# Attention and mixture of experts on one core: projection products over three PSUM banks, and five moves around them

**Trace summary.** How to read it: one execution, slowest core, us unless ns; L and a number is a source line. 1 busy time by engine, 2 the same in 40 slices (tenths; PEclk the granted TensorE clock), 3 DMA queues, 4 the chain that set the end, 5 groups by cost and what they waited for, 6 DMA issues and landing times.

```text
span 1435.1 us, 22100 instructions
## 1 busy us (share of the span) xinstructions
PE 1371.9 (96%) x7463; PEld 666.9 (46%) x7463; DVE 966.6 (67%) x2688; ACT 862.8 (60%) x2063; POOL 333.9 (23%) x301
## 2 busy tenths in 40 slices
PE   4999799999997999999999999999999999999987
PEld 2554345554443444444444444444444444444443
DVE  6678543333877697677777777777667777777674
ACT  4562344554765666666767666666666676666662
POOL 1155512335146443030303031120303030303000
PEclk9999899999999999999999999999999999999999
DMA  5885246653749785645465565645464546555546
GB/s 199 276 281 169 73 140 207 204 173 114 155 91 175 124 161 89 137 91 117 89 130 104 113 133 103 132 89 118 89 140 89 118 94 132 101 112 111 106 81 184
DMA packets 396095, 191.79 MB, mean 134 GB/s; under 512 B 337168, under 2 KB 353552, under 8 KB 395856
## 3 DMA queue, kind: packets, MB, share of 16 engines
q1 hardware_dynamic: 390304, 171.76, 53.1%
q0 software_dynamic: 5680, 18.62, 5.0%
HBM read 71.06 MB, written 35.39 MB: 74 GB/s over the span
## 4 chain that ended last, share of the span: by engine, by line
PE 72%; DVE 11%; DMA 3%; ACT 1%; issue 1%; POOL 1%; SPq 0%; DVEq 0%
PE outb L1224 22%; PE gen L1224 18%; PE sco L1224 18%; PE att L1224 12%; DVE high_half L1141 4%; DMA low_half<-low_half 2%; DVE acc L1172 1%; DVE low_half L1181 1%; DVE low_half L1159 1%; DVE low_half L1154 1%; PE sco L1253 1%; DVE negmax L1147 1%; PE att L1313 1%; POOL high_half L521 1%; ACT high_half L738 1%
## 5 line engine op out<-in xcount | busy, mean ns | idle before, releaser
L738 ACT ACTIVATE high_half<-high_half,negmax,score_scale 128x32 f32<-128x32 f32 (+15 forms) x512 | 307.9, 602 | 237.5 <-DVE negmax L1147 235.3
L1141 DVE CUSTOM_DVE_ANT_0 high_half<-sco,causal 128x32 f32<-128x32 f32 (+15 forms) x512 | 197.8, 438 | 272.2 <-PE sco L1224 272.1
L1224 PE MATMUL gen<-xt,high_half 128*128 128x512 f16 x1632 | 375.5, 380 | 0.0
L1224 PE MATMUL outb<-high_half,low_half 128*128 128x512 f16 x1536 | 352.5, 379 | 16.9 <-DVE acc L1172 16.7
L491 POOL TENSOR_SCALAR high_half<-high_half,cscale 128x512 f32<-128x512 f32 x64 | 100.7, 1574 | 704.4 <-ACT high_half L710 360.9
L766 ACT ACTIVATE low_half<-high_half,rinv 128x32 f16<-128x32 f32 (+15 forms) x512 | 224.1, 510 | 56.1 <-DVE rinv L1189 56.1
L1181 DVE SCALAR_TENSOR_TENSOR low_half<-high_half,rinv,low_half 128x32 f16<-128x32 f32 (+15 forms) x512 | 253.2, 555 | 1.9 <-ACT low_half L766 1.9
L1224 PEld LDWEIGHTS outb<-high_half,low_half 128*128 128x128 f16 x1536 | 147.5, 98 | 207.7 <-issue 23.3
L1224 PE MATMUL att<-low_half,high_half 128*128 128x512 f16 x960 | 230.7, 382 | 10.6 <-DMA low_half<-low_half 10.6
L1224 PEld LDWEIGHTS gen<-xt,high_half 128*128 128x128 f16 x1632 | 158.5, 98 | 174.9 <-issue 1.9
L1224 PE MATMUL sco<-high_half,low_half 128*128 128x32 f16 (+15 forms) x1536 | 200.3, 279 | 3.1 <-DVE rowmax L1141 3.1
(11 more groups left out here) (144 smaller groups left out, 1093.7 us busy)
## 6 DMA issues: line engine op xcount, KB each, us to landing
yrows<-high_half SPq DMA_DIRECT2D x39, 256.0 KB, 2.8
vrows<-high_half SPq DMA_DIRECT2D x32, 256.0 KB, 3.1
krows<-high_half SPq DMA_DIRECT2D x32, 256.0 KB, 2.4
high_half<-in_L_attn_w_q_dram SPq DMA_DIRECT2D x8, 1024.0 KB, 5.8
high_half<-krows SPq DMA_DIRECT2D x32, 256.0 KB, 3.2
high_half<-vrows SPq DMA_DIRECT2D x32, 256.0 KB, 3.5
high_half<-in_L_attn_w_o_dram SPq DMA_DIRECT2D x8, 1024.0 KB, 6.5
low_half<-in_L_ffn_W_e_dram SPq DMA_DIRECT2D x6, 1024.0 KB, 8.1
```

Source lines behind the costliest of these rows:

```text
L738: last = act.activation(row, row, ACT.Exp, bias=negmax[:, i, c:c + 1], scale=score_scale[:, (it // B) % 2:(it // B) % 2 + 1], accum_out=ro ...
L1141: ins = dve.tensor_tensor_reduce(pr[i][:, a:a + w], sco[SCORE_BANK[f % FILLS_IT]][:, at:at + w], causal[:, S - w:S], 1.0, LOWEST, ALU.add, ...
L1224: ins = pe.matmul(dst, stat(a), mov(b), start=(i == 0 and m == 0), stop=(i == n - 1 and m == len(PARTS) - 1))
```

**Timings so far.**

| what | value |
|---|---|
| three runs | median 1432.66 us (1432.15 to 1433.87) |
| the profiled execution | 1437.35 us, its span 1435.1 us |
| TensorE busy | 1371.9 us, 96% of the span |
| DVE, ACT, POOL busy | 966.6, 862.8, 333.9 us |

**Task.**

```python
xn = layernorm(x)
q = (xn @ w_q).reshape(B, S, 8, 4, 128)      # 8 key heads, 4 query heads each
k, v = xn @ w_k, xn @ w_v                    # (B, S, 8, 128)
scores = einsum('bqhgd,bkhd->bhgqk', q, k) * 128 ** -0.5     # causal mask, softmax
attn = einsum('bhgqk,bkhd->bqhgd', softmax(scores), v)
ffn = relu(einsum('bsd,edh->bseh', xn, W_e) + b_e)   # 8 experts, the 2 best by xn @ W_gate + b_gate
out = x + attn @ w_o + mean_of_2(ffn)
```

**Patch.**

1. `fill_q` and `fill_out` share three banks, `gen0`, `gen1` and `outb`, in turn. A fill now waits for what was read from the bank three fills ago: `fill_out` for a `q_low`, `fill_q` for an `add_out` of an earlier pass. The score banks are also taken strictly in turn.
2. `fill_hot` moves from f = 43 to f = 50, `fill_ranks` from 31 to 32, and the instructions around them by one fill or more.
3. POOL adds the expert rows in the order of the batches, each lot after the first iteration of the batch's own diagonal (iterations 0, 5, 10, 15); the fourth lot in two halves.
4. The last iteration takes its tiles in the order 2, 3, 1, 0.
5. The first half of the V weights is loaded in two transfers, the maximum of each taken by itself; POOL normalises all 16 tiles; the third to fifth `turn_x` and `copy_xt` stand elsewhere.

```diff
-        return FILLS_IT * (m // QT) + FIRST_FILL[m % QT] + u
+        return FIRST_FILL[m] + u
+    LAST_ORDER = (2, 3, 1, 0)
+    def tile_of(m):
+        return LAST_ORDER[m % QT] if m // QT == NIT - 1 else m % QT
+        work = (gen[0], gen[1], outb)
+        def q_bank(qi):
+            return work[2 * qi % 3]
+        def out_bank(m):
+            return work[(2 * m + 21) % 3]
...
-            load_kv(0)
+            load_first_wv(0)
+            load_first_wv(1)
...
-            for t in range(QT, NT):
+            for t in range(NT):
                 normalise(t)
...
-            order = [TOP * QT * ((it + 2) % B) + j for it in range(B) for j in range(TOP * QT)]
+            order = list(range(TOP * NT))
...
-            add_ffn(order, 0, PER)
+            def add_batch(b, first, last):
+                pool.wait_ge(out_added, QT * (B * b + b + 1))
+                add_ffn(order, b * PER + first, b * PER + last)
             group_q_lo(1)
-            add_ffn(order, PER, 2 * PER)
-            pool.wait_ge(out_added, QT)
-            add_ffn(order, 2 * PER, 3 * PER)
+            add_batch(0, 0, PER)
             group_o_lo(1)
-            pool.wait_ge(out_added, 2 * QT)
-            add_ffn(order, 3 * PER, 4 * PER)
-            for g in range(2, NKV):
-                group_q_lo(g)
+            group_q_lo(2)
+            add_batch(1, 0, PER)
+            group_o_lo(2)
+            group_q_lo(3)
+            group_o_lo(3)
+            add_batch(2, 0, PER)
+            group_q_lo(4)
+            group_o_lo(4)
+            add_batch(3, 0, PER // 2)
+            group_q_lo(5)
+            add_batch(3, PER // 2, PER)
...
+            first_wv_max(0)
+            low(0)
+            first_wv_max(1)
...
-                if f == 31:
+                if f == 32:
                     fill_ranks()
...
-                if f == 43:
+                if f == 50:
                     fill_hot()
...
-                if qi >= 2:
-                    pe.wait_ge(q_ready, qi - 1)
+                if qi >= 12:
+                    pe.wait_ge(out_added, qi - 11)
+                elif qi >= 3:
+                    pe.wait_ge(q_ready, qi - 2)
...
-                if m >= 1:
-                    pe.wait_ge(out_added, m)
+                if m + 9 < STEPS:
+                    pe.wait_ge(q_ready, m + 10)
+                else:
+                    pe.wait_ge(out_added, m - 2)
```

More of the change, by code:

```diff
@@ L51, in attention_moe, with score_bank @@
     FILLS = (((0, 1, 2, 3),), ((0, 3), (1, 2)), ((0,), (1,), (2,), (3,)), ((0,), (1,), (2,), (3,)))
-    FIRST_FILL = [sum(len(f) for f in FILLS[:i]) for i in range(QT)]
     FILLS_IT = sum(len(f) for f in FILLS)
-    SCORE_BANK = (0, 1, 2, 0, 1, 2, 0, 1, 2, 0, 1)
-    assert FILLS_IT == len(SCORE_BANK) == 11
+    LAST_ORDER = (2, 3, 1, 0)
+    def tile_of(m):
+        return LAST_ORDER[m % QT] if m // QT == NIT - 1 else m % QT
+    FIRST_FILL = [0]
+    for m in range(STEPS):
+        FIRST_FILL.append(FIRST_FILL[-1] + len(FILLS[tile_of(m)]))
+    def score_bank(f):
+        return f % 3
     PR_AT = [sum(width(c) for c in range(CT * i)) for i in range(QT + 1)]
@@ L235, in attention_moe @@
         wkv_loaded = [sem(f"wkv_loaded{m}") for m in range(4)]
+        first_wv_loaded = [sem(f"first_wv_loaded{i}") for i in range(2)]
         we_loaded = [sem(f"we_loaded{e}") for e in range(NE)]
@@ L670, in _ @@
             x_high(3)
+            copy_xt(1)
             for i in range(4):
                 kv_piece_hi(0, i)
-            for t in range(1, QT):
-                copy_xt(t)
+            copy_xt(2)
+            copy_xt(3)
             for f in range(FILLS_KV):
@@ L1317, in _ @@
             pe.wait_ge(consts, 8)
-            for t in range(2):
-                turn_x(t)
+            turn_x(0)
             spread_turn(FOR_V0, few)
+            turn_x(1)
             spread_all(FOR_V0, few)
-            for t in range(2, QT):
-                turn_x(t)
+            turn_x(2)
             for f in range(FILLS_KV):
                 fill_kv(f)
+                if f == 0:
+                    turn_x(3)
                 if f == 0:
```

146 lines of the change are left out of this document (72 added, 74 removed).

**After the run.** The kernel now needs 3.3% less time.

The changed kernel takes 1385.51 us (median of 4 runs, 1383.34 to 1389.65) against 1433.26 for the kernel before beside it (4 runs, 1432.15 to 1435.59). The ratio is 0.967, 95% interval 0.964 to 0.970. Five more runs of the same kernel in a later job had a median of 1385.10 (1383.27 to 1391.33) and a ratio of 0.966 (0.964 to 0.968). The forecast was 1384.8, with a range of 1377 to 1397.

What follows compares the result with a forecast made beforehand. PE bounds the kernel, busy 1371.9 of 1435.1 us, so gains come from its 63.2 us of standing and low clock. 4.0 + 2.0 + 11.7 + 4.1 + 14.8 + 3.5 + 7.8 = 47.9 off median 1432.66: 1384.8, range 1377 to 1397.

Steps and rivals of the forecast that it cites:

- The start: Up to the second V fill, which begins at about 22.6 instead of 26.76: 4.0 us gained, bounds 1.6 and 5.
- The key weights on DVE: At the start: if DVE is what the K fills wait for, the gain is 1.6 us only.
- Ranks and one-hots: Ranks hidden behind a fill, 2.0 us; one-hot products find all rows there and the next fill runs fast, 11.7 us.
- POOL ends at 158.4: One-hot rows: POOL ends at 158.4, PE comes to them at 163.2, 4.8 us of cover.
- First passes and 400 to 530: First attention passes: mask wait and slow fill gone, 4.1 us; 400 to 530: transpose stall and `add_out` waits, 14.8 us.
- The steady passes: Steady attention: 18 waits of PE on `add_out`, at most 0.5 us each, 3.8 in all; 3.5 us gained.
- The end: After 1310: 10.4 us of waits on `add_out` and transposes shrink to 2.6; 7.8 us gained, bounds 4 and 9.5.
- A collision can come back: Rival: lot 3's last gathers meet group 4's query weights; one full stall costs 10.5 us, giving 1395; chance 0.12.
- My sign for it: Sign that the prediction is wrong: a transpose lands later than 12 us anywhere, about what PE leaves it.
- POOL's adds hold DVE in the steady stretch: Rival: 24 adds moved to steady passes delay DVE, 1 or 2 us per lot (1389) or 3.7 (1396); chance 0.07.
- The ring does not lower the clock: Rival, query fills: shared banks pause PE until its clock falls, 4.7 us each, 1535 at one per iteration; chance 0.02.

Runs made afterwards that it cites:

- undoing the ring alone: The changed kernel with query projections back in their two banks and every output projection in outb, with the old waits: 1403.98 us, ratio 0.978.
- `ring_only`: The kernel before with only the three shared banks in turn and their waits added: 1421.67 us, ratio 0.990.

**What of the prediction held, step by step.**

**The start** (4.0 predicted). The chain of steps held, the second fill to a tenth. The key weights on DVE, named as a bound, took 0.4 of it back: 3.7 in the trace, 2.3 to 3.8 in the times.

**Ranks and one-hots** (2.0 and 11.7). No wait at either, high clock, and the lead at the first `add_out` of 21.5 against 21.8 holds both with the first passes. Moving the products back alone cost 11 to 13. The step "POOL ends at 158.4" missed by 1.8: 33.6 us for the rows instead of the 31.9 of before. The cover is 3.2 us, and a longer delay of POOL would have shown.

**First passes and 400 to 530** (4.1 and 14.8). The mechanism is shown: the stall follows the gathers, and goes with them. Undoing the lots cost 12 to 13 of the 14.6 that these two terms gave the lots. The stretch gained 16.8 where 14.8 were forecast. Between the same marks, undoing the lots alone cost 12.9 and undoing the ring alone 2.0, which makes 14.9; so some 2 us are gained only by both together, or are the luck of the profiled execution of before, and the runs do not decide which.

**The steady passes** (3.5) is the step that failed. "18 waits of at most 0.5 us, 3.8 in all" took the idle time shown for the cost. The trace gives 7.8, twice as much. Each wait also takes away the overlap of two matmuls, 0.16 us, and 6 more output projections came late by 0.19 within the overlap and are listed nowhere: 3.8, 2.9 and 1.1 are 7.9. The sum has the same fault wherever it took a wait at its shown length; where it went by starts and ends, as at the one-hots, it has not.

**The end** (7.8) gained 7.5 in the trace: 3.5 by the ring alone (`ring_only`), and 3.9 are lost again without the order. One more transpose came late than forecast, 1.5 us. What balanced it is my estimate and not shown: the hidden part of six waits on `add_out`, 1.0.

**Why the median fits nevertheless.** I took the gain off the median as if both executions had the same luck. The profiled one of before held the full stall, 10.5 us, and was 4.1 above the median of the runs beside the changed kernel; the profiled one of after had none and was 2.2 below. That is 6.3 of luck, against 5.7 that the sum lacked. The two nearly cancel. The other runs of before had their stalls too, to go by the granted clock; how large these were no trace shows.

**The rivals.** A collision can come back, at lot 1 and not at lot 3: 4.8 of wait in one trace of a variant. Of the two slowest executions of the changed kernel, the one at 1391.3 has a mean granted clock of 0.997 where the other eight have 1.00, so it may be such; the one at 1389.7 has 1.00. No trace of either was taken. In the median it isn't seen. My sign for it, a transpose that lands later than 12 us, was badly set: 13.2 is past it, and left PE without a wait over 1.7 behind the start. POOL's adds hold DVE in the steady stretch, 1.9 us in the group shown above, and PE has no wait from it as long as the ring stands. By the rule on the lock I had put 3.7 per lot; PE lost none of it. The ring does not lower the clock: 1.00 for 745 us. The Trainium skill (TensorE: Matmul & The Clock Gate, "A second HAM failure mode: psum-queue depth-cycling") describes a kernel in which short pauses between banks cost the clock; here neither the three banks without pauses nor the variant with 18 pauses of 0.2 to 1 us between 530 and 1260 did.

**What to carry to other kernels.**

A wait of PE costs its shown length plus the overlap between two matmuls (0.16 us here), and waits of 0.2 us are worth almost twice what they add up to; count them, and don't only sum them. Better still, compare when fills start. When several engines meet a deadline from different sides, move the work without a deadline (here the adds of expert rows) out of the stretch where loads and transposes meet, and give the accumulators a second and third bank before relying on the engine that empties them. And before a gain is laid on a median, ask how the stall in the profiled execution compares with those of the others; the time and the mean granted clock of each run are a first hint.

**What the runs showed that I had not expected.**

A DMA transpose is at the mercy of what runs beside it: its landing lay between 3.1 and 8.7 us without gathers, and at up to 22.3 us when 1 MB of weights and the gathers of expert rows were under way. Whether it is late enough to stop PE differs from run to run of one kernel, and may make much of the spread: 1428.8 to 1438.7 before, 1383.3 to 1391.3 after, and 1420.7 to 1422.5 in the four runs without gathers. That it does is not shown; the variant without the ring keeps the gathers of the changed kernel, and its five times lie within 2.3 us too.

POOL's 32 one-hot rows took 31.9 us before, 33.6 after and 30.3 with the products early, with the same instructions. A row takes 0.78 us, but 2.5 to 2.9 where DVE makes low halves of weights, with an instruction of 2.3 to 2.4 us that reads two operands from SBUF. DVE's maxima of weights are as long (two of 2.3 us run beside the rows), but read one operand, and no row beside them takes more than 0.81. One of the slow rows after, and DVE beside it:

```profile
156.98 2.47 POOL L542 TENSOR_SCALAR high_half<-low_half,high_half 128x128 f16<-128x128 f16 x1
156.40 2.39 DVE L908 SCALAR_TENSOR_TENSOR low_half<-low_half,cscale 128x2048 f16<-128x2048 f32 x1
```

There are three such rows in the kernel before, four after and two with the products early, 1.7 us each, and that is the whole difference. So DVE holds POOL here as POOL's adds hold DVE, and that is what shortened the cover.
